# Two-layer compressed interaction network in float32: products of a field group as operations of 2048 columns, loads with 32 rows outermost

## The chip, the cores and the metric

One core of a Trainium2 chip runs the kernel. The metric is the device time in microseconds (us) of one execution; the number for a kernel is the median of its runs. In this text TensorE is also PE, VectorE DVE, ScalarE ACT, GpSimd POOL, and SyncE SP.

## The reference

The input has a batch of 512 with 32 fields of dimension 64. Everything is float32. Two layers of 128 outputs follow, each a product of all pairs of a hidden row with a field row, a matrix product over the pairs, a bias and a ReLU:

```python
def _cin(x, weights, biases):
    B, F, D = x.shape
    hidden = x
    finals = []
    for i, (w, b) in enumerate(zip(weights, biases)):
        size = w.shape[0]
        z = jnp.einsum('bhd,bfd->bhfd', hidden, x).reshape(B, hidden.shape[1] * F, D)
        y = jax.nn.relu(jnp.einsum('bcd,oc->bod', z, w) + b[None, :, None])
        if i != n_layers - 1:
            hidden, direct = (y[:, :size // 2, :], y[:, size // 2:, :])
        else:
            direct = y
        finals.append(direct)
    return jnp.concatenate(finals, axis=1).sum(-1)
```

Layer 0 has 32 x 32 pairs, layer 1 has 64 x 32 = 2048. The output is 192 sums over the 64 dimensions for each batch entry.

## The kernel before

The input is laid out as 32 rows (and 16 of them again) of N = 32768 columns, batch times dimension, so that neighbouring rows lie 128 KiB apart in memory. The kernel goes through 64 blocks of C = 512 columns. In each block, layer 0 and layer 1 are computed for all columns.

Layer 0 uses that the pair (i, j) and the pair (j, i) are the same product. `x4` holds the 32 rows four times on 128 partitions, `rot` holds four tiles with rows shifted by 0 to 15, and their product (`square`, on POOL, line 323, 2048 columns wide) gives all pairs with a shift up to 15. The pairs with a shift of 16 come from `rot16` and are one more product, `xz` (line 334).

A float32 product on PE is either "whole" (two passes' records per product) or "split": the operand is divided into a high part of type float32r (an ACT copy) and a low part (operand minus high part, on DVE or POOL), the weights likewise, and three float32r products (high with high, low weights with high, high weights with low) take its place. Layer 0 is split from block 3 on: `sqh` on ACT (line 393), `sql` on POOL (line 339), 12 products, and one for the rest (`xzs`).

Layer 1 goes by four field groups v of 8 fields ("units") and four hidden groups q. PE broadcasts the 8 fields of a group to all 128 partitions (`xb`, in PSUM, line 621). The hidden rows come from layer 0's ReLU `y0r` and are copied by DMA, each row eight times, into `hid8` (line 254, 4 DMAs a block). DVE multiplies `xb` with `hid8` in two operations of 1024 columns: `form_a` (line 529) writes hidden groups 0 and 1 to `za` in SBUF, `form_b` (line 538) writes groups 2 and 3 to `zb` in PSUM. The part in `zb` is always split: ACT writes `bh` (line 438), DVE `bl` (line 544). Of the part in `za`, three tiles of eight are split (`ah` on ACT, line 431; `al` on POOL, line 352) and five are whole. So a block has 11 split and 5 whole tiles in layer 1. Results accumulate in one PSUM bank each, of two (`y`). ACT adds up the direct rows of layer 0 eight times 64 columns (`sum0`, line 415), DVE reduces layer 1's (`sum1`, line 548).

Each engine works through its own list in an order written out by hand (`PE_ORDER`, `DVE_ORDER`, `ACT_ORDER`, `POOL_ORDER`), with semaphores between them; nothing is planned at run time. A loop body holds six blocks. Layer 0 runs two blocks ahead of layer 1 (`AHEAD = 2`). All loads are issued by SP in one queue. A round of it is `load(n + 2)`, which waits until `sql` of block n has been written (x4 and rot have two buffers), and then `copy_hidden(n)`, which waits for `relu0` of n. The source patterns of x4 and rot are

```python
rows = bass.AP(x_rows.tensor, x_rows.offset + KK * j * N, [[N, KK], [N, F], [1, N]])
rows = bass.AP(x_rows.tensor, x_rows.offset, [[0, KK], [N, F], [1, N]])
```

with KK = 4 and F = 32: the first dimension has 4 entries (its step is N for rot, line 214, and 0 for x4, line 218), the second 32.

Of the kernel before, what the change touches and what calls it, by code (L numbers as in the profile page):

```python
# [5 lines left out]
F32 = mybir.dt.float32  # L6
# [15 lines left out]
AHEAD = 2  # L38
A_TILES_SPLIT = {2: 2, 3: 1}

A_SPLIT = tuple(A_TILES_SPLIT)
A_NATIVE = tuple(v for v in range(UNITS) if A_TILES_SPLIT.get(v, 0) < 2)
# [3 lines left out]
XB_LEAD = 3  # L46
HEAD = 6
BODY = 6

PE_ORDER = (('X', 0), ('X', 1), ('A', 0), ('A', 1), ('B', 0), ('X', 2), ('B', 1), ('layer0', 0),
            ('A', 2), ('B', 2), ('X', 3), ('A', 3), ('B', 3))
PE_ORDER_FIRST = (('layer0 of 1', 0), ('A', 0), ('X', 0), ('B', 0), ('A', 1), ('X', 1), ('B', 1),
                  ('layer0', 0), ('A', 2), ('X', 2), ('B', 2), ('A', 3), ('X', 3), ('B', 3))
DVE_ORDER = (('A', 0), ('L', -1), ('B', 0), ('A', 1), ('L', 0), ('B', 1), ('A', 2), ('L', 1),
             ('B', 2), ('sum1', 0), ('A', 3), ('L', 2), ('B', 3))  # L60
ACT_ORDER = (('B', 0), ('relu0', 0), ('square_high', 0), ('B', 1), ('relu1', 0), ('sum0', 0),
             ('sum0', 1), ('xz_high', 0), ('sum0', 2), ('A', 2), ('B', 2), ('sum0', 3),
             ('sum0', 4), ('sum0', 5), ('sum0', 6), ('A', 3), ('B', 3), ('sum0', 7))
POOL_ORDER = (('square', 0), ('low_a', -1), ('xz', 0), ('square_low', 0), ('xz_low', 0),
              ('low_a', 2))
XB_RING, ZB_RING = 4, 1
Z_RING, B_RING, A_RING, SQ_RING, HID_RING, XZ_RING = 6, 4, 2, 2, 3, 3


def cin_kernel(nc: bass.Bass, x_rows, w0_near, w0_far, w1_tiles, b0, b1, out):  # L70
# [4 lines left out]

    def unit(b, v):
        return UNITS * b + v

    def units_done(b, v, past):

        return unit(b, v) + 1 + UNITS * past

    def a_splits_done(b, v, past):
        return len(A_SPLIT) * b + sum(s <= v for s in A_SPLIT) + len(A_SPLIT) * past

    assert BODY * len(A_SPLIT) % A_RING == BODY % SQ_RING == BODY % HID_RING == BODY % XZ_RING == BODY % 2 == 0
    assert all(BODY * UNITS % ring == 0 for ring in (Z_RING, B_RING, XB_RING, ZB_RING))

    ctx = ExitStack()
    with ctx:
# [3 lines left out]
        def sem(name):  # L96
            return ctx.enter_context(nc.semaphore(name))


        N_SPLIT = UNITS + len(A_SPLIT)  # L100
        w0s, rs = sb("w0s", [P, 4, P]), sb("rs", [P, P])
        w0h, w0l = sb("w0h", [P, 4, P], F32R), sb("w0l", [P, 4, P], F32R)
        w1h, w1l = sb("w1h", [P, N_SPLIT, 2, P], F32R), sb("w1l", [P, N_SPLIT, 2, P], F32R)
        w1n = sb("w1n", [P, len(A_NATIVE), 2, P])
# [5 lines left out]
        x4 = sb("x4", [P, 2, C])  # L110
        rot = sb("rot", [P, 2, 4, C])
        rot16 = sb("rot16", [P, 2, C])


        xz, xzs = sb("xz", [P, C]), sb("xzs", [P, XZ_RING, C], F32R)

        sqh, sql = sb("sqh", [P, SQ_RING, 4, C], F32R), sb("sql", [P, SQ_RING, 4, C], F32R)

        za = sb("za", [P, Z_RING, 2, C])
        bh, bl = sb("bh", [P, B_RING, 2, C], F32R), sb("bl", [P, B_RING, 2, C], F32R)  # L120
        ah, al = sb("ah", [P, A_RING, 2, C], F32R), sb("al", [P, A_RING, 2, C], F32R)

        y0r, y1r = sb("y0r", [P, C]), sb("y1r", [P, C])
        hid8 = sb("hid8", [P, HID_RING, QUARTERS, C])
# [3 lines left out]
        xb = ctx.enter_context(nc.psum_tensor("xb", [P, XB_RING, C], F32))  # L128
        zb = ctx.enter_context(nc.psum_tensor("zb", [P, ZB_RING, 2, C], F32))


        w1raw = za[:, 0:2].rearrange("p r k (c o) -> p (r k c) o", o=P).rearrange(
            "p (v h k) o -> p v h k o", h=2, k=2)
        w0a = za[:, 2, 0, :].rearrange("p (j o) -> p j o", j=4)
        w0b = za[:, 2, 1, :].rearrange("p (j o) -> p j o", j=4)
        ra, rb = za[:, 3, 1, 0:P], za[:, 3, 1, P:2 * P]
        picks = hid8[:, HID_RING - 1, 0]
# [34 lines left out]

        def xb_of(b, v):
            return xb[:, unit(b, v) % XB_RING]

        def y1_of(b):

            return y[:, b % 2, :]

        def y0_of(n):  # L180

            return y[:, 1 if n == 1 else (n - 1) % 2, :]

        def zb_of(b, v):
            return zb[:, unit(b, v) % ZB_RING]
# [9 lines left out]
        def squares_done(n, past):  # L195

            return n + 1 - SQUARES_DVE + past

        def splits0_done(n, past):

            return n + 1 - NATIVE0 + past
# [5 lines left out]
        def _(sp):  # L207
            def load(n, past):

                cols = bass.ds(n * C + C * past, C)  # L210

                def load_rot(j, s_in=s_rot_in[n % 2]):

                    rows = bass.AP(x_rows.tensor, x_rows.offset + KK * j * N, [[N, KK], [N, F], [1, N]])
                    sp.dma_start(rot[:, n % 2, j, :], rows[:, :, cols]).then_inc(s_in, 16)  # L215

                def load_x4():
                    rows = bass.AP(x_rows.tensor, x_rows.offset, [[0, KK], [N, F], [1, N]])
                    sp.dma_start(x4[:, n % 2, :], rows[:, :, cols]).then_inc(s_x4_in[n % 2], 16)  # L219

                def load_rot16():
                    for row in (F, 3 * F):
                        sp.dma_start(rot16[row:row + F, n % 2, :],  # L223
                                     x_rows[16:16 + F, cols]).then_inc(s_rot16_in[n % 2], 16)

                if n < 2:
                    load_x4()

                    for j in range(2):
                        load_rot(j, s_first_rot_in if n == 0 else s_rot_in[n])  # L230
                    if n == 0:
                        sp.wait_ge(s_ones, 1)
                    load_rot16()
                    load_rot(2)
                    load_rot(3)
                    return
                if n - 2 < NATIVE0:
                    sp.wait_ge(s_square_used, n - 1)
                else:
                    sp.wait_ge(s_square_low, splits0_done(n - 2, past))  # L240
                for j in range(4):
                    load_rot(j)
                sp.wait_ge(s_xz, n - 1 + past)
                load_x4()
                load_rot16()

            def copy_hidden(n, past):


                sp.wait_ge(s_relu0, n + 1 + past)  # L250
                for q in range(QUARTERS):
                    s_in = (s_hid_a_in, s_hid_b_in)[q // 2][n % 2]
                    copies = y0r[q * H:(q + 1) * H, :].unsqueeze(1).broadcast_to([H, G, C])
                    sp.dma_start(hid8[:, n % HID_RING, q, :], copies).then_inc(s_in, 16)  # L254

            load(0, 0)
            for raw, w in ((ra, w0_near), (rb, w0_far)):
                rows = bass.AP(w.tensor, w.offset + 512 * P, [[0, KK], [P, F], [1, P]])
                sp.dma_start(raw, rows).then_inc(s_wr_in, 16)
# [15 lines left out]
            def iteration(b, past):  # L275
# [5 lines left out]
                if n + 2 <= LAST:  # L281
                    load(n + 2, past)
# [434 lines left out]
```

## Time and profile before

| | us |
|---|---|
| median of 3 runs (1177.87 to 1180.94) | 1179.16 |
| the profiled execution | 1179.82 |
| its span in the trace | 1177.8 |
| PE busy in the span | 1065.0 (90%) |
| DVE busy | 962.7 (82%) |
| POOL busy | 963.4 (82%) |
| ACT busy | 748.0 (64%) |

The span runs from the first to the last instruction that the profiler shows. Busy times are of one engine; PE's are modelled at their ends, as matmuls are pipelined. DMA moved 162.08 MB, 138 GB/s on average, nearly all of it by SP's queue, whose packets took 52.4% of the time of the 16 DMA engines. A share of 1.0 would be all 16 engines busy all the time.

### The profile page before, as it was taken

To read this page: it belongs to the slowest core of one execution; us is meant where nothing else is said; L and a number is where in the kernel's file an instruction comes from. 1 tells how busy PE (TensorE), PEld (TensorE's weight loads), DVE (VectorE), ACT (ScalarE), POOL (GpSimd) and SP (SyncE) were. 2 spreads that over 40 slices of the span, in tenths; PEclk is the share of its full clock that TensorE was granted. 3 is DMA by queue.
4 is the path that set the end of the run, shared out by engine and by line. 5 is a ranking of instruction groups with operands and counts; after the bars stand their busy time and mean duration, and the time that the engine had idled before them with its cause. 6 is when DMAs were issued, how large, how long until landed. Compare 5 with 4: busy or idle time off the path is not lost.

```text
span 1177.8 us, 15148 instructions
## 1 busy us (share of the span) xinstructions
PE 1065.0 (90%) x3843; PEld 731.5 (62%) x3843; DVE 962.7 (82%) x853; ACT 748.0 (64%) x1671; POOL 963.4 (82%) x386
## 2 busy tenths in 40 slices
PE   6479989999898998999999898999998998999998
PEld 2246666666666666666666666666665676666665
DVE  2557898888888888888889789888879888889888
ACT  1255676576676676676576576667667667667664
POOL 1177988888988888988888888888888898898872
PEclk8779999999999999999999999999999999999999
DMA  4454565554554555555565455455455455455542
GB/s 128 124 147 128 150 152 136 145 152 133 142 149 136 138 153 135 140 150 134 139 154 147 129 149 146 134 147 150 131 143 152 131 147 148 131 145 154 132 76 47
DMA packets 87395, 162.08 MB, mean 138 GB/s; under 512 B 7880, under 2 KB 9192, under 8 KB 87208
## 3 DMA queue, kind: packets, MB, share of 16 engines
q1 hardware_dynamic: 86296, 161.02, 52.4%
q10 hardware_dynamic: 1040, 0.51, 0.2%
q14 instruction: 51, 0.42, 0.1%
q8 instruction: 8, 0.13, 0.0%
HBM read 93.96 MB, written 0.39 MB: 80 GB/s over the span
## 4 chain that ended last, share of the span: by engine, by line
POOL 48%; issue 17%; SPq 15%; DMA 14%; DVE 3%; POOLq 1%; PE 0%; ACT 0%; ACTq 0%; DVEq 0%
POOL sql L339 18%; POOL rot L323 11%; DMA x<-x_rows 11%; POOL al L352 10%; SPq L215 8%; POOL xz L334 5%; POOL xzs L346 4%; SPq L254 2%; SPq L223 2%; SPq L219 2%; DMA hid<-y0r 2%; DVE bl L544 1%; DVE za L529 1%; DMA za<-w_far 1%; DMA rot<-x_rows 1%
## 5 line engine op out<-in xcount | busy, mean ns | idle before, releaser
L438 ACT ACTIVATE bh<-zb 128x1024 fp32r<-128x1024 f32 x256 | 261.4, 1021 | 368.9 <-DVE zb L538 365.5
L529 DVE TENSOR_TENSOR za<-xb,hid 128x1024 f32<-128x1024 f32 x256 | 311.3, 1216 | 151.8 <-DMA hid<-y0r 151.8
L339 POOL TENSOR_TENSOR sql<-rot,sqh 128x2048 fp32r<-128x2048 f32 x61 | 279.6, 4584 | 104.0 <-ACT sqh L393 104.0
L538 DVE TENSOR_TENSOR zb<-xb,hid 128x1024 f32<-128x1024 f32 x256 | 315.5, 1232 | 14.5 <-DVE bl L544 2.2
L544 DVE TENSOR_TENSOR bl<-zb,bh 128x1024 fp32r<-128x1024 f32 x256 | 312.7, 1221 | 14.7 <-ACT bh L438 13.9
L323 POOL TENSOR_TENSOR rot<-x,rot 128x2048 f32<-128x2048 f32 x62 | 285.7, 4608 | 35.8 <-DMA x<-x_rows 35.3
L649 PE MATMUL y<-za,w1n 128*128 128x512 f32 x640 | 300.6, 600 | 0.0
L352 POOL TENSOR_TENSOR al<-za,ah 128x1024 fp32r<-128x1024 f32 (+1 forms) x128 | 236.2, 1845 | 29.4 <-ACT ah L431 20.3
L629 PE MATMUL y<-bh,w1h 128*128 128x512 f32 x512 | 228.6, 447 | 0.0
L629 PE MATMUL y<-bh,w1l 128*128 128x512 f32 x512 | 203.9, 398 | 0.0
L649 PEld LDWEIGHTS y<-za,w1n 128*128 128x128 f32 x640 | 124.0, 194 | 106.8 <-issue 91.9
L633 PE MATMUL y<-bl,w1h 128*128 128x512 f32 x512 | 162.9, 400 | 0.1
L633 PE MATMUL y<-al,w1h 128*128 128x512 f32 x192 | 72.2, 430 | 80.0 <-POOL al L352 80.0
L415 ACT ACTIVATE y0r<-y0r 64x64 f32<-64x64 f32 x512 | 125.2, 245 | 6.1
L629 PEld LDWEIGHTS y<-bh,w1l 128*128 128x128 f32 x512 | 97.5, 191 | 34.5 <-issue 15.1
L629 PEld LDWEIGHTS y<-bh,w1h 128*128 128x128 f32 x512 | 97.4, 190 | 32.7 <-issue 15.1
L393 ACT ACTIVATE sqh<-rot 128x2048 fp32r<-128x2048 f32 x61 | 116.1, 1903 | 0.0
L633 PEld LDWEIGHTS y<-bl,w1h 128*128 128x128 f32 x512 | 98.4, 192 | 22.8 <-DVE bl L544 0.5
L431 ACT ACTIVATE ah<-za 128x1024 fp32r<-128x1024 f32 (+1 forms) x128 | 108.4, 847 | 3.7 <-DVE za L529 0.7
L334 POOL TENSOR_TENSOR xz<-x,rot 128x512 f32<-128x512 f32 x64 | 83.5, 1304 | 26.1 <-DMA rot<-x_rows 26.1
L633 PEld LDWEIGHTS y<-al,w1h 128*128 128x128 f32 x192 | 35.8, 189 | 110.7 <-POOL al L352 105.5
L629 PE MATMUL y<-ah,w1h 128*128 128x512 f32 x192 | 101.0, 526 | 0.0
(48 smaller groups left out, 1133.1 us busy)
## 6 DMA issues: line engine op xcount, KB each, us to landing
rot<-x_rows SPq DMA_DIRECT2D x256, 256.0 KB
hid<-y0r SPq DMA_DIRECT2D x256, 256.0 KB, 7.0
x<-x_rows SPq DMA_DIRECT2D x64, 256.0 KB
rot<-x_rows SPq DMA_DIRECT2D x128, 64.0 KB, 8.2
za<-w_tiles SPq DMA_DIRECT2D x1, 1024.0 KB, 8.6
za<-w_near ACTq DMA_DIRECT2D x1, 256.0 KB, 3.0
out<-sums SPq DMA_DIRECT2D x1, 256.0 KB, 2.0
za<-w_far ACTq DMA_DIRECT2D x1, 192.0 KB, 4.2
```

What stands on the lines that cost most here:

```text
L323: done(nc.gpsimd.tensor_tensor(rot[:, n % 2], x4[:, n % 2, :].unsqueeze(1).broadcast_to([P, 4, C]), rot[:, n % 2], ALU.mult), s_square, sq ...
L334: done(nc.gpsimd.tensor_tensor(xz[:, :], x4[:, n % 2, :], rot16[:, n % 2, :], ALU.mult), s_xz, n + 1 + past)
L339: done(nc.gpsimd.tensor_tensor(sql[:, n % SQ_RING], rot[:, n % 2], sqh[:, n % SQ_RING], ALU.subtract), s_square_low, splits0_done(n, past))
L352: done(nc.gpsimd.tensor_tensor(al[:, k % A_RING, 0:tiles], za[:, unit(b, v) % Z_RING, 0:tiles], ah[:, k % A_RING, 0:tiles], ALU.subtract), ...
L415: nc.scalar.activation(rows, rows, ACT.Copy, accum_out=sums0[HID:P, bass.ds(n * SB + i + SB * past, 1)]).then_inc(s_sum0, 1)
L438: nc.scalar.activation(bh[:, unit(b, v) % B_RING], zb_of(b, v), ACT.Copy).then_inc(s_b_high, 1)
L529: nc.vector.tensor_tensor(za[:, u % Z_RING], fields, hid8[:, b % HID_RING, 0:2, :], ALU.mult).then_inc(s_a, 1)
L538: nc.vector.tensor_tensor(zb_of(b, v), fields, hid8[:, b % HID_RING, 2:4, :], ALU.mult).then_inc(s_b, 1)
L544: nc.vector.tensor_tensor(bl[:, r], zb_of(b, v), bh[:, r], ALU.subtract).then_inc(s_b_low, 1)
L629: nc.tensor.matmul(y1_of(b), w[:, k_w, k, :], high[:, k, :], start=start and k == 0 and w is w1h, stop=False)
L633: last = nc.tensor.matmul(y1_of(b), w1h[:, k_w, k, :], low[:, k, :], start=False, stop=stop and k == tiles - 1)
L649: nc.tensor.matmul(y1_of(b), w1n[:, A_NATIVE.index(v), k, :], za[:, unit(b, v) % Z_RING, k, :], start=v == 0 and k == tiles, stop=False)
```

## The change

- **Loads.** The patterns of x4 and rot now begin with the 32 rows and repeat or shift them inside (partition 4f + k instead of 32k + f), and the layer 0 weights are reordered on the host to match. rot16 and its product in each block go. In their place, for every group of four blocks, `xq` (32 rows, each twice, for two blocks side by side on each half of the partitions) and `xm` (rows 16 further on every second partition) are loaded, multiplied (`rest`), split (`xq_high`, `xq_low`) and copied by four DMAs into `xs`, a ring of eight blocks.
- **Wide products.** A field group is one DVE operation of 2048 columns. Groups 1 and 3 go to `za`, groups 0 and 2 to `zb`, which fills four PSUM banks and is one buffer; `xb` has two buffers instead of four. `bh` and `bl` are operations of 2048 columns, two a block each; `ah` and `al` of 1024, two a block each.
- **Tiles.** 12 of 16 tiles are split (all of groups 0 and 2, half of 1 and 3), 4 whole.
- **Sums.** sum0 covers 128 partitions; sum1 moves from DVE to ACT: eight ReLUs of 64 columns a block out of PSUM, each with its sum. The square's high part is two ACT operations of 1024 columns.
- **Order.** Squares run three blocks ahead (`SQ_AHEAD = 3`), layer 0's products two. A loop body holds eight blocks. hid8 has two buffers instead of three. SP issues the copy of y0 ahead of the loads; the copy reads y0r rows eight apart instead of 16 neighbouring ones.

In the diff, the `iteration` functions follow each other as SP's, POOL's, ACT's and PE's; in the last two the conditions on the block number are left out (`xq_high` comes in every fourth block only).

```diff
-                    rows = bass.AP(x_rows.tensor, x_rows.offset + KK * j * N, [[N, KK], [N, F], [1, N]])
+                rows = bass.AP(x_rows.tensor, x_rows.offset + KK * j * N, [[N, F], [N, KK], [1, N]])
...
-                    rows = bass.AP(x_rows.tensor, x_rows.offset, [[0, KK], [N, F], [1, N]])
+                rows = bass.AP(x_rows.tensor, x_rows.offset, [[N, F], [0, KK], [1, N]])
...
+            def load_xq(g, past):
+                if g >= 1:
+                    sp.wait_ge(s_xql, GROUP * g + past)
+                for c in range(2):
+                    cols = bass.ds((GROUP * g + 2 * c) * C + C * past, 2 * C)
+                    rows = bass.AP(x_rows.tensor, x_rows.offset, [[N, F], [0, 2], [1, N]])
+                    sp.dma_start(xq[2 * F * c:2 * F * (c + 1)], rows[:, :, cols]).then_inc(s_xq_in, 16)
+                    sp.dma_start(xm[2 * F * c + 1:2 * F * (c + 1):2], x_rows[16:16 + F, cols]).then_inc(s_xq_in, 16)
+
+            def copy_xs(g, past):
...
+                    for part, half in ((xqh, c), (xql, 1 - c)):
+                        sp.dma_start(xs[2 * F * half:2 * F * (half + 1), first:first + 2].bitcast(F32),
+                                     part[2 * F * c:2 * F * (c + 1)].bitcast(F32)).then_inc(s_xs_in[first // 2], 16)
+
+            def copy_y0(n, past):
+                sp.wait_ge(s_relu0, n + 1 + past)
...
+                    copies = y0r[4 * (q % 2) + 2 * (q // 2):P:G, :].unsqueeze(1).broadcast_to([H, G, C])
+                    sp.dma_start(hid8[:, n % 2, q, :], copies).then_inc(s_hid_in[n % 2], 16)
...
+            def iteration(b, past):
+                n, m = b + AHEAD, b + SQ_AHEAD
+                if b % GROUP == 0 and 2 <= b // GROUP + 2 < GROUPS:
+                    load_xq(b // GROUP + 2, past)
+                if b % GROUP == 0 and 1 <= b // GROUP + 1 < GROUPS:
+                    copy_xs(b // GROUP + 1, past)
+                if 0 <= n <= LAST:
+                    copy_y0(n, past)
+                if 2 <= m + 2 <= LAST and b >= -SQ_AHEAD:
+                    load(m + 2, past)
...
+            def iteration(b, past):
+                m = b + SQ_AHEAD
+                if b >= 1:
+                    low_a(b - 1, 3, past)
+                if SQUARES_DVE <= m <= LAST:
+                    square(m, past)
+                if b >= 0:
+                    low_a(b, 1, past)
+                if b % GROUP == 2 and 1 <= b // GROUP + 2 < GROUPS:
+                    rest(b // GROUP + 2, past)
+                if b % GROUP == 3 and 1 <= b // GROUP + 2 < GROUPS:
+                    xq_low(b // GROUP + 2, past)
+                if NATIVE0 <= m <= LAST:
+                    square_low(m, past)
...
+            def sum1(b, i, past):
+                act.wait_ge(s_a_used, a_done(b, 3, past))
+                cols = slice(i * D, (i + 1) * D)
+                nc.scalar.activation(y1r[:, cols], y1_of(b)[:, cols], ACT.Relu, bias=bias1[:, :],
+                                     accum_out=sums1[:, bass.ds(b * SB + i + SB * past, 1)]).then_inc(s_sum1, 1)
...
+            def iteration(b, past):
+                    high_b(b, 0, past)
+                    high_a(b, 1, past)
+                    for i in range(SB):
+                        sum1(b - 1, i, past)
+                    square_high(m, 0, past)
+                    square_high(m, 1, past)
+                    high_b(b, 2, past)
+                    high_a(b, 3, past)
+                    xq_high(b // GROUP + 2, past)
+                    relu0(n, past)
+                    for i in range(SB):
+                        sum0(n, i, past)
...
+            def form(b, v, past):
...
+                to = za[:, v // 2] if v % 2 else zb[:, :]
+                fields = xb[:, v % 2].unsqueeze(1).broadcast_to([P, QUARTERS, C])
+                nc.vector.tensor_tensor(to, fields, hid8[:, b % 2], ALU.mult).then_inc(s_m, 1)
...
+                for v in (0, 2):
+                    form(b, v, past)
+                    form(b, v + 1, past)
+                    low_b(b, v, past)
...
+            def iteration(b, past):
+                    broadcast(b, 2, past)
+                    high_terms(b, 0, past)
+                    broadcast(b, 3, past)
+                    whole(b, 1, past)
+                    high_a(b, 1, past)
+                    low_terms(b, 0, past)
+                    layer0(n, past)
+                    low_a(b, 1, past)
+                    broadcast(b + 1, 0, past)
+                    high_terms(b, 2, past)
+                    broadcast(b + 1, 1, past)
+                    whole(b, 3, past)
+                    high_a(b, 3, past)
+                    low_terms(b, 2, past)
+                    low_a(b, 3, past)
```

## Rows read from the trace of the kernel before

**Rows 1.** Timeline of DVE: start, duration, engine, line, operation; heads of blocks 0, 1, 61, 63.
```profile
42.00 1.22 DVE L529 TENSOR_TENSOR za<-xb,hid 128x1024 f32<-128x1024 f32 x1
...
72.38 1.22 DVE L529 TENSOR_TENSOR za<-xb,hid 128x1024 f32<-128x1024 f32 x1 [4.82 <-DMA hid<-y0r]
...
1125.87 1.22 DVE L529 TENSOR_TENSOR za<-xb,hid 128x1024 f32<-128x1024 f32 x1 [3.01 <-DMA hid<-y0r]
...
1155.77 1.21 DVE L529 TENSOR_TENSOR za<-xb,hid 128x1024 f32<-128x1024 f32 x1
```

**Rows 2.** Waits: who waited for whom, us in total, times, longest.
```profile
DVE za L529 <- DMA hid<-y0r: 151.8, 61, 4.8
...
POOL sql L339 <- ACT sqh L393: 104.0, 61, 2.6
```

**Rows 3.** Timeline of SP: first load, then one round.
```profile
0.74 0.75 SPq L219 DMA_DIRECT2D x<-x_rows  x1
...
612.66 5.91 SPq L215 DMA_DIRECT2D rot<-x_rows  x4
618.76 2.37 SPq L219 DMA_DIRECT2D x<-x_rows  x1
621.33 2.89 SPq L223 DMA_DIRECT2D rot<-x_rows  x2
624.27 5.19 SPq L254 DMA_DIRECT2D hid<-y0r  x4
```

**Rows 4.** Stretches of 2 us: busy by engine, then PE clock, DMA share, GB/s.
```profile
602.00:604.00 2.00, 2.00 (x10) 1.41 (x8) 1.90 (x2) 0.00 (x0) 2.00 (x1) 1.00 0.26 99
...
608.00:610.00 2.00, 2.00 (x6) 0.89 (x5) 2.00 (x2) 1.98 (x6) 2.00 (x1) 1.00 0.86 165
610.00:612.00 2.00, 2.00 (x8) 1.15 (x7) 1.97 (x4) 1.93 (x5) 2.00 (x1) 1.00 0.95 201
```

**Rows 5.** DMA issues on the page: count, KB each, us to landing.
```profile
rot<-x_rows SPq DMA_DIRECT2D x256, 256.0 KB
...
x<-x_rows SPq DMA_DIRECT2D x64, 256.0 KB
```

**Rows 6.** Timeline of PE: two split products, then whole ones of one stretch.
```profile
600.30 0.39 PE L629 MATMUL y<-ah,w1h 128*128 128x512 f32 x1
600.53 0.39 PE L629 MATMUL y<-ah,w1l 128*128 128x512 f32 x1
...
607.73 3.59 PE L649 MATMUL y<-za,w1n 128*128 128x512 f32 x8
```

**Rows 7.** Stretch from 94 to 600 us, columns as in rows 4.
```profile
94.00:600.00 506.00, 469.38 (x1728) 327.39 (x1728) 428.63 (x375) 339.10 (x753) 441.79 (x175) 0.98 0.55 143
```

**Rows 8.** Groups by line and shape, DVE: count, busy us, mean ns, idle before.
```profile
L544 DVE TENSOR_TENSOR bl<-zb,bh 128x1024 fp32r<-128x1024 f32 x256 | 312.7, 1221 | 14.7 <-ACT bh L438 13.9
...
L498 DVE TENSOR_TENSOR w0l<-w0s,w0h 128x512 fp32r<-128x512 f32 x1 | 0.7, 683 | 0.0
```

**Rows 9.** Groups by line and shape, POOL.
```profile
L323 POOL TENSOR_TENSOR rot<-x,rot 128x2048 f32<-128x2048 f32 x62 | 285.7, 4608 | 35.8 <-DMA x<-x_rows 35.3
L339 POOL TENSOR_TENSOR sql<-rot,sqh 128x2048 fp32r<-128x2048 f32 x61 | 279.6, 4584 | 104.0 <-ACT sqh L393 104.0
...
L352 POOL TENSOR_TENSOR al<-za,ah 128x1024 fp32r<-128x1024 f32 x64 | 154.4, 2413 | 28.1 <-ACT ah L431 19.0 <-POOL xzs L346 8.6
```

**Rows 10.** Groups by line and shape, ACT.
```profile
L438 ACT ACTIVATE bh<-zb 128x1024 fp32r<-128x1024 f32 x256 | 261.4, 1021 | 368.9 <-DVE zb L538 365.5
L415 ACT ACTIVATE y0r<-y0r 64x64 f32<-64x64 f32 x512 | 125.2, 245 | 6.1
L393 ACT ACTIVATE sqh<-rot 128x2048 fp32r<-128x2048 f32 x61 | 116.1, 1903 | 0.0
L415 ACT ACTIVATION_READ_ACCUMULATOR y0r<-y0r x432 | 79.1, 183 | 0.0
...
L431 ACT ACTIVATE ah<-za 128x1024 fp32r<-128x1024 f32 x64 | 67.9, 1061 | 1.5
```

More of the change, by code:

```diff
@@ L37 @@
 QUARTERS = HID // H
[L38 to L42, printed above, removed]
+GROUP = 4
+XS_RING = 2 * GROUP
+SPLIT_TILES = tuple((v, q) for v in (0, 2) for q in range(QUARTERS)) + tuple((v, q) for v in (1, 3) for q in (2, 3))
+WHOLE_TILES = tuple((v, q) for v in (1, 3) for q in (0, 1))
+AHEAD, SQ_AHEAD = 2, 3
 NATIVE0 = 3
@@ L45 @@
 WARM_UP = 6
[L46 to L67, printed above, removed]
+FIRST, BODY, TRIPS = 3, 8, 6
 def cin_kernel(nc: bass.Bass, x_rows, w0_near, w0_far, w1_tiles, b0, b1, out):
@@ L74, in cin_kernel @@
     LAST = NB - 1
[L78 to L89, printed above, removed]
+    GROUPS = NB // GROUP
     ctx = ExitStack()
@@ L108, in cin_kernel @@
         bias0, bias1 = sb("bias0", [P, 1]), sb("bias1", [P, 1])
[L110 to L121, printed above, removed]
+        x4, rot = sb("x4", [P, 2, C]), sb("rot", [P, 2, 4, C])
@@ L180, in y0_of @@
         def y0_of(n):
[L182 to L185 removed]
+            return y[:, (n - 1) % 2, :]
         def landed(dmas, n, past):
@@ L275, in iteration @@
-            def iteration(b, past):
-                n = b + AHEAD
-                if n == 0:
-                    copy_hidden(0, 0)
-                    load(2, 0)
-                    return
-                if n + 2 <= LAST:
-                    load(n + 2, past)
-                if n <= LAST:
-                    copy_hidden(n, past)
-                if n == 1:
-                    put_wr()
+                for half in range(2):
+                    for first, w in ((1, wr_high), (F + 1, wr_low)):
+                        row = 2 * F * half + first
+                        sp.dma_start(wr[row:2 * F * half + first + F - 1:2, :].bitcast(F32),
+                                     w[0:16, :].bitcast(F32)).then_inc(s_wr_put, 16)
@@ new lines, in xq_low, with square @@
+            def xq_low(g, past):
+                pool.wait_ge(s_xqh, GROUP * (g + 1) + past)
+                nc.gpsimd.tensor_tensor(xql[:, :, :], xq[:, :, :], xqh[:, :, :], ALU.subtract).then_inc(s_xql, GROUP)
+            def square(m, past):
+                pool.wait_ge(s_x4_in[m % 2], landed(1, m, past))
+                pool.wait_ge(s_rot_in[m % 2], rot_landed(m, past))
+                nc.gpsimd.tensor_tensor(rot[:, m % 2], x4[:, m % 2, :].unsqueeze(1).broadcast_to([P, 4, C]),
+                                        rot[:, m % 2], ALU.mult).then_inc(s_sq, 1)
@@ new lines, in square_low @@
+            def square_low(m, past):
+                pool.wait_ge(s_sqh, sqh_done(m, past))
+                nc.gpsimd.tensor_tensor(sql[:, m % 2], rot[:, m % 2], sqh[:, m % 2], ALU.subtract).then_inc(s_sql, 1)
+            def low_a(b, v, past):
+                pool.wait_ge(s_ah, a_done(b, v, past))
+                nc.gpsimd.tensor_tensor(al[:, v // 2], za[:, v // 2, 2:4], ah[:, v // 2], ALU.subtract).then_inc(s_al, 1)
+            pool.wait_ge(s_pick1, 2)
+            rest(0, 0)
+            xq_low(0, 0)
@@ L374, in _ @@
             blocks(pool, iteration)
-            for name, v in POOL_ORDER:
-                if name == "low_a" and v < 0:
-                    low_a(LAST, UNITS + v, 0)
+            low_a(LAST, 3, 0)
         @block.scalar
@@ L469, in _ @@
             blocks(act, iteration)
-            relu1(LAST, 0)
+            for i in range(SB):
+                sum1(LAST, i, 0)
         @block.vector
@@ new lines, in low_terms, with whole @@
+            def low_terms(b, v, past):
+                pe.wait_ge(s_bl, b_done(b, v, past))
+                for q in range(QUARTERS):
+                    last = nc.tensor.matmul(y1_of(b), w1h[:, SPLIT_TILES.index((v, q)), :], bl[:, v // 2, q, :],
+                                            start=False, stop=False)
+                last.then_inc(s_b_used, 1)
+            def whole(b, v, past):
+                pe.wait_ge(s_m, m_done(b, v, past))
+                for q in (0, 1):
+                    nc.tensor.matmul(y1_of(b), w1n[:, WHOLE_TILES.index((v, q)), :], za[:, v // 2, q, :],
+                                     start=False, stop=False)
```

537 lines of the change are left out of this document (215 added, 322 removed).

## The prediction, made before the changed kernel was run

> **What bounds the kernel now.** I began with the page's busy shares: the fullest engine, TensorE (PE), is busy for 90% of the span, but its ends are modelled; VectorE (DVE) and GpSimd (POOL) have 82%. No compute engine is full, so I counted the time of one block of 512 columns. Block 0 begins on DVE at 42.00 us, block 1 at 72.38, block 61 at 1125.87, block 63 at 1155.77 [rows 1]: (1125.87 - 72.38) / 60 = 17.56 us a block in the steady part, and 14.95 in the last ones, once no load is left. Next the waits: at the head of 61 blocks DVE waits for the copies of hid, 151.8 us in total, 2.5 us a block; POOL waits 104.0 us for ScalarE's (ACT) high parts of the squares [rows 2]. So DVE's own work, 14.95 us, isn't the bound; the copies come late.
>
> Why they are late is in SyncE's queue and the DMA rows. One round of SP issues rot x4 (5.91 us), x (2.37), rot16 x2 (2.89) and hid x4 (5.19), one right behind the other [rows 3]. But issuing is cheap where nothing is queued: the first x of the run takes 0.75 us [rows 3]. The long issues are back-pressure. The table of 2 us stretches shows of what: for most of a block the DMA engines have a share of 0.26 and move 99 GB/s, and 0.86 to 0.95 with 165 to 201 GB/s only while hid is copied [rows 4]. 0.26 of 16 engines is 4 engines, at 25 GB/s each. The share never falls below that. So the loads of x and rot, whose source patterns begin with a dimension of 4 (lines 214 and 218), run on four engines: 5 x 256 KB [rows 5] = 1.31 MB at 99 GB/s = 13.2 us. The same four engines must also do their part of hid, whose copies take 5.19 us. 13.2 + 5.2 = 18.4, less some overlap where the other twelve run ahead: that is the 17.56. The bound is four DMA engines, and everything else waits for it.
>
> The Trainium skill ("DMA: Bandwidth & Descriptors", on why a DMA increments its semaphore by 16) says that a DMA is spread over the largest number up to 16 that divides the slowest dimension of both patterns; by that rule, the trace agrees (0.26), and patterns that begin with [N, F], 32 rows, get all 16.
>
> **DMA after.** x and rot begin with 32; rot16 goes; new are, for each four blocks, two xq loads of 256 KB, two xm of 128 KB and four xs copies of 256 KB. Per block: loads 1280 + 192 = 1472 KB = 1.51 MB, copies 1024 + 256 = 1280 KB = 1.31 MB. Bounds: all of it at the rate of the hid stretch, 201 GB/s [rows 4], is 14.0 us; with loads at four times 99 GB/s it is 3.8 + 6.5 = 10.3 us. I take 12: either end is under what the engines need below, so DMA leaves the path. DMAs issued: 9 a block and 8 each four blocks, 11 on average, as before; at 0.75 us unblocked [rows 3] that is 8.3 us. The order on SP is better too: before, copy_hidden stood behind the load of two blocks on, which waits for sql (11 us of issue ahead of it); now copy_y0 is issued first. Every fourth round the eight group DMAs (1.83 MB, 9 us at 201 GB/s) stand ahead of it; relu0 of block b+2 ends some 14 us after block b starts, and its copy is needed at 2 x 15.8 = 31.6, so 17 us are there for 9 + 6 us. A second cover to lose: load(b+5) waits for sql; its square comes 16 us later on POOL (al, square, al, sql, al), against 6.5 us of transfer.
>
> The skill warns against this change in one place (same page, "Latency and other measured facts"): loads whose rows lie a large power of two apart ran at 207 GB/s for 512 KiB and 103 for 4 MiB. Rows of x_rows lie 128 KiB apart; no row of this trace shows it beyond the 99 GB/s of four engines. By the 207 the sum would be 7.3 + 6.5 = 13.8 us and nothing changes.
>
> **TensorE.** Successive float32r products start 0.23 us apart (600.30, 600.53), and eight records of whole float32 products, two for each product, take 3.59 us including the last one's drain, 0.43 each [rows 6]. Before: 33 split products, 13 of layer 0, 4 broadcasts = 50 x 0.2285 = 11.4, and 5 whole x 0.86 = 4.3: 15.7 us. After: 12 split tiles x 3 = 36, + 13 + 4 = 53 x 0.2285 = 12.1, and 4 x 0.86 = 3.4: 15.55 us. The granted clock is 0.98 from 94 to 600 us [rows 7], which in a full PE costs 2%: 15.87.
>
> **DVE.** 512 columns take 683 ns and 1024 take 1221, so 1.05 ns a column and 0.14 us for each instruction [rows 8]; 2048 columns then cost 2.30 us. Twelve operations of 1.22 (14.7) and a reduction become six of 2.30 = 13.8 us; bounded below by 6 x 2.15 (no fixed part at all), above by 6 x 2.46 (twice the row). Six fixed parts (0.9 us) and the reduction are saved beside work that isn't the bound, so they are worth nothing directly.
>
> **POOL.** Square 4.61, sql 4.58, two al of 1024 columns at 2.41, and rest and xq_low of 1024 columns once in four blocks, 2 x 2.41 / 4 = 1.2 [rows 9]: 15.2 us, before 15.05. POOL comes right behind PE.
>
> **ACT.** ACT takes 0.82 ns a column from 1024 to 2048 columns (1061 and 1903), so bh of 2048 costs 1.02 + 0.84 = 1.86 us [rows 10]. Two bh 3.7, two ah 2.1, the square's halves 2.1, relu0 0.7, eight sum0 at 0.245 = 2.0, eight sum1, each a ReLU of 64 columns out of PSUM with its sum: not in the trace; between 0.245 (the SBUF sum) and 0.43 (with its read of the accumulator, 183 ns, in full). I take 0.30, near the row: 2.4. xq 0.3. Together 13.3 us (12.9 to 14.4).
>
> **The ring between them.** zb is one buffer now. DVE: form 0, form 1, low 0, form 2, form 3, low 2, 2.3 us each. ACT's bh of form 0 (1.86) lies beside form 1 (2.30): hidden. For bh 2, ACT comes from the sums at 7.9 and the squares at 10.0, ends bh at 11.9, and DVE wants it at 11.5: 0.4 us, within DVE's slack of 1.8. The chains that close over one block: last low product, sum1 2.4, sqh 2.1, bh 1.9, then PE's rest of the block 6.1: 12.5; or sum1, sqh, sql 4.6, al 2.4, last products 0.7: 12.2. Both are under 15.55. So what is late next is PE itself, with POOL 0.3 behind. Between 15.55 and 15.87 I take 15.8 us a block.
>
> **The sum.** Block 0 starts behind more bytes (xq and its copy stand ahead of hid; 9.3 MB are queued before hid 0 has landed: 26 to 46 us at the two rates, plus some 6 us of relu and waits) but faster: 32 to 52 us against 42.0; I take 40, and 1.5 for the first block's whole products. Then 61 blocks x 15.8 = 964; two last ones without layer 0, on DVE, 15 each = 30; from the last block's start to the end 25 (22.0 before, 1177.8 - 1155.77, plus the longer sums on ACT). 40 + 1.5 + 964 + 30 + 25 = 1060 us of span. The profiled execution took 1179.82 us against a span of 1177.8, 2.0 more: 1062 us. Its time lies 0.06% over the median of the three runs, 1179.16, so nothing is corrected. That is 10% less than before.
>
> **Rivals.**
> A, ACT's order becomes the bound: sum1 waits for the last products of the block before, and the squares and bh 2 stand behind it in order. If bh 0 and ah 1 (2.9 us) fall into the chain over POOL as well, and a sum1 costs 0.43 (+1.0), it is 12.2 + 2.9 + 1.0 = 16.1, with eight handoffs of 0.1: 16.9 us a block, 1062 + 61 x 1.1 = 1129. For it: 104 us of waits for sqh already. Against it: ACT has 2.3 us of slack, and bh 0 waits only for DVE.
> B, the slow side: sixteen engines draw no more from x_rows than four did. The copies take 6.5 us, so from (17.56 - 6.5 = 11.1 us for 1.51 MB) 136 GB/s downwards the kernel is slower than before; at 99 GB/s it is 15.2 + 6.5 = 21.7 us a block, 1062 + 63 x 5.9 = 1434. For it: no load here ran above 99 GB/s. Against it: four engines show 25 GB/s each, a level with no sign of crowding between them. The skill's 103 GB/s for rows 4 MiB apart would be this case.
> C, the loads do not spread: x and rot stay on four engines, 13.2 + 6.5 = 19.7 us a block, about 1300. It would need the spread to hang on something other than the first dimension.
>
> **Chances.** Forecast 0.80 (blocks of 15.55 to 16.4 us and a start of 32 to 50: 1037 to 1108), A 0.13, B 0.05, C 0.02. The range leaves out B, C and the slower half of A: 1036 to 1112. A measurement of this kernel tells 0.3% from no change. Faster 0.92, within 0.3% 0.02, slower 0.06.
>
> **What would show it.** The DMA share no longer rests at 0.26 but swings between high values and near nothing, and loads move well over 100 GB/s (B: they don't; C: 0.26 stays). DVE's wait for hid goes. PE's products come 0.23 us apart with hardly a gap, blocks 15.8 us apart; POOL busy over 95% of a block. DVE's 2048 columns at 2.3 us, bh at 1.86, sum1 near 0.3. I am wrong if PE waits long for al, bh or bl in every block (A), or if blocks start 17 us apart or more.

## The result, and the profile after

The changed kernel takes 1062.74 us (median of four runs, 1062.68 to 1064.16) against 1178.76 beside it: a ratio of 0.9016, 95% interval 0.9001 to 0.9032. The prediction was 1062. The profiled execution has a span of 1060.9 us (forecast 1060).

The page of the changed kernel: busy times, and the chain that ended last (the work followed back from the last instruction, at each step to what released it), with the same chain of the kernel before as the last line.

```profile
PE 1018.2 (96%) x3904; PEld 737.9 (70%) x3904; DVE 881.7 (83%) x403; ACT 830.5 (78%) x2516; POOL 947.0 (89%) x290
...
PE 89%; ACT 3%; issue 2%; SPq 2%; DMA 1%; DVE 1%; POOL 0%; ACTq 0%; DVEq 0%; POOLq 0%
...
POOL 48%; issue 17%; SPq 15%; DMA 14%; DVE 3%; POOLq 1%; PE 0%; ACT 0%; ACTq 0%; DVEq 0%
```

PE makes up 89% of the chain; DMA and SP's queue have gone from 14 and 15% to 1 and 2%. The chain before also held 48% of POOL, and by itself it would not have named four DMA engines; e1 below leaves POOL's work as it is and gains all the same. The heads of blocks 0, 1, 2, 3 and 61 on DVE, to set against [rows 1]:

```profile
45.75 2.30 DVE L470 TENSOR_TENSOR zb<-xb,hid 128x2048 f32<-128x2048 f32 x1
...
62.14 2.30 DVE L470 TENSOR_TENSOR zb<-xb,hid 128x2048 f32<-128x2048 f32 x1 [2.42 <-PE xb L531]
...
82.11 2.30 DVE L470 TENSOR_TENSOR zb<-xb,hid 128x2048 f32<-128x2048 f32 x1 [2.24 <-DMA hid<-y0r]
...
98.11 2.30 DVE L470 TENSOR_TENSOR zb<-xb,hid 128x2048 f32<-128x2048 f32 x1 [1.99 <-PE xb L531]
...
1009.56 2.30 DVE L470 TENSOR_TENSOR zb<-xb,hid 128x2048 f32<-128x2048 f32 x1 [1.09 <-PE xb L531]
```

From block 3 to 61: (1009.56 - 98.11) / 58 = 15.71 us a block, 17.51 before over the same blocks (17.56 from block 1 on). What holds DVE up at a block's head is now PE's broadcast. The waits of the whole run, to set against [rows 2]:

```profile
ACT y0r L349 <- PE y L493: 91.7, 61, 3.1
DVE bl L474 <- ACT bh L369: 76.0, 66, 4.2
...
DVE zb L470 <- PE xb L531: 58.6, 56, 2.4
...
POOL sql L287 <- ACT sqh L340: 32.0, 30, 1.6
...
DVE zb L470 <- DMA hid<-y0r: 2.2, 1, 2.2
```

DVE's wait for hid went from 151.8 us in 61 blocks to 2.2 us, once. The others wait for PE, or for each other within their slack. Stretches of 2 us, columns as in [rows 4]:

```profile
618.00:620.00 2.00, 2.00 (x11) 1.63 (x10) 1.90 (x2) 1.81 (x11) 2.00 (x2) 1.00 0.00 0
620.00:622.00 2.00, 2.00 (x8) 1.13 (x6) 2.00 (x2) 1.85 (x9) 2.00 (x2) 1.00 0.95 234
...
652.00:654.00 2.00, 2.00 (x7) 1.13 (x6) 2.00 (x2) 1.89 (x2) 2.00 (x1) 1.00 1.01 276
...
656.00:658.00 2.00, 2.00 (x11) 1.63 (x10) 1.90 (x2) 2.00 (x15) 2.00 (x2) 1.00 1.02 373
...
660.00:662.00 2.00, 2.00 (x11) 1.63 (x10) 1.01 (x1) 2.00 (x3) 2.00 (x2) 1.00 0.00 0
```

Before, the share rested at 0.26. Now it is near 1 in stretches, with up to 373 GB/s, and 0.00 in others. Over the steady part and by shape:

```profile
100.00:1000.00 900.00, 893.53 (x3493) 655.97 (x3492) 772.27 (x345) 741.92 (x2239) 863.29 (x257) 1.00 0.65 179
...
L470 DVE TENSOR_TENSOR zb<-xb,hid 128x2048 f32<-128x2048 f32 x128 | 294.4, 2300 | 68.2 <-PE xb L531 58.6 <-DMA hid<-y0r 2.2
...
L369 ACT ACTIVATE bh<-zb 128x2048 fp32r<-128x2048 f32 x128 | 242.5, 1895 | 33.8 <-DVE zb L470 14.3 <-PE y L549 13.8 <-DVE za L470 3.3
```

### The profile page after: what moved, and what is told of

The parts are those of the page before. It is cut to its first block, busy times and chain, and to the rows that moved or that the text cites. A ratio compares the mean times of both kernels' runs of the same rounds, so it can differ in the third digit from the quotient of the medians.

```text
span 1060.9 us, 15335 instructions
## 1 busy us (share of the span) xinstructions
PE 1018.2 (96%) x3904; PEld 737.9 (70%) x3904; DVE 881.7 (83%) x403; ACT 830.5 (78%) x2516; POOL 947.0 (89%) x290
## 4 chain that ended last, share of the span: by engine, by line
PE 89%; ACT 3%; issue 2%; SPq 2%; DMA 1%; DVE 1%; POOL 0%; ACTq 0%; DVEq 0%; POOLq 0%
PE y L543 21%; PE y L556 20%; PE y L563 11%; PE y L549 10%; PE y L518 10%; PE y L521 5%; PE xb L531 5%; PE y L569 5%; ACT bh L369 1%; PE y L493 1%; DMA za<-w_far 1%; ACT unused L354 1%; SPq L202 1%; DVE w1l L453 0%; SPq L172 0%
## 5 line engine op out<-in xcount | busy, mean ns | idle before, releaser
L474 DVE TENSOR_TENSOR bl<-zb,bh 128x2048 fp32r<-128x2048 f32 x128 | 292.8, 2287 | 76.0 <-ACT bh L369 76.0
L470 DVE TENSOR_TENSOR zb<-xb,hid 128x2048 f32<-128x2048 f32 x128 | 294.4, 2300 | 68.2 <-PE xb L531 58.6
L291 POOL TENSOR_TENSOR al<-za,ah 128x1024 fp32r<-128x1024 f32 x128 | 308.1, 2407 | 34.0 <-ACT ah L375 34.0
L470 DVE TENSOR_TENSOR za<-xb,hid 128x2048 f32<-128x2048 f32 x128 | 292.0, 2281 | 0.0
L369 ACT ACTIVATE bh<-zb 128x2048 fp32r<-128x2048 f32 x128 | 242.5, 1895 | 33.8 <-DVE zb L470 14.3
L362 ACT ACTIVATE y1r<-y,bias 128x64 f32<-128x64 f32 x512 | 152.5, 321 | 34.8 <-PE y L569 34.8
L375 ACT ACTIVATE ah<-za 128x1024 fp32r<-128x1024 f32 x128 | 137.8, 1076 | 15.4 <-DVE za L470 15.4
L354 ACT ACTIVATE unused<-y0r 128x64 f32<-128x64 f32 x512 | 123.8, 243 | 6.7
L340 ACT ACTIVATE sqh<-rot 128x1024 fp32r<-128x1024 f32 x122 | 124.2, 1087 | 5.7 <-POOL rot L282 5.7
L531 PE MATMUL xb<-xs,pick 128*128 128x512 f32 x256 | 100.8, 394 | 13.5 <-DVE zb L470 13.5
```

Source lines behind the costliest of these rows:

```text
L291: nc.gpsimd.tensor_tensor(al[:, v // 2], za[:, v // 2, 2:4], ah[:, v // 2], ALU.subtract).then_inc(s_al, 1)
L362: nc.scalar.activation(y1r[:, cols], y1_of(b)[:, cols], ACT.Relu, bias=bias1[:, :], accum_out=sums1[:, bass.ds(b * SB + i + SB * past, 1)] ...
L369: nc.scalar.activation(bh[:, v // 2], zb[:, :], ACT.Copy).then_inc(s_bh, 1)
L470: nc.vector.tensor_tensor(to, fields, hid8[:, b % 2], ALU.mult).then_inc(s_m, 1)
L474: nc.vector.tensor_tensor(bl[:, v // 2], zb[:, :], bh[:, v // 2], ALU.subtract).then_inc(s_bl, 1)
L531: nc.tensor.matmul(xb[:, v % 2], pick[:, v, :], xs[:, b % XS_RING, :], start=True, stop=True).then_inc(s_xb, 1)
```

## The experiments

The question was what in a change of five parts made the gain. All kernels ran beside the kernel before, which took 1179.7 to 1180.2 us in these comparisons. A time "against the changed kernel" is a difference to its 1062.74.

**The spread of the loads alone (e1), in the kernel before.**

```diff
-                    rows = bass.AP(x_rows.tensor, x_rows.offset + KK * j * N, [[N, KK], [N, F], [1, N]])
+                    rows = bass.AP(x_rows.tensor, x_rows.offset + KK * j * N, [[N, F], [N, KK], [1, N]])
...
-                    rows = bass.AP(x_rows.tensor, x_rows.offset, [[0, KK], [N, F], [1, N]])
+                    rows = bass.AP(x_rows.tensor, x_rows.offset, [[N, F], [0, KK], [1, N]])
```

> The kernel before, with only the two source patterns of x4 and rot changed so that the 32 rows are the first dimension; the layer 0 weights and the rest term keep the old partition order, so the layer 0 sums are not the reference's, while every operation keeps its size. Theory (four DMA engines are the bound of the kernel before): the DMA share no longer rests at 0.26, DVE's wait for hid goes, and a block falls from 17.56 us to what PE (15.7) and POOL (15.05 plus its idle gaps, some 0.5) need, 15.7 to 16.2 us: 1178 - 62 x 1.6 = 1079 us, 1060 to 1095. Rival (the wide operations and the new order bring the gain; the queue order with the copy of y0r behind the loads is the bound): less than a third of the gain, over 1140 us.

Measured 1042.45 us, ratio 0.8834 (0.8819 to 0.8849): more than the theory's range, and 20.3 us faster than the whole change. Its page and its steady part:

```profile
PE 1026.5 (99%) x3843; PEld 724.8 (70%) x3843; DVE 964.3 (93%) x853; ACT 755.2 (73%) x1671; POOL 965.0 (93%) x386
...
60.00:1000.00 940.00, 940.00 (x3579) 672.59 (x3577) 885.52 (x777) 705.18 (x1548) 917.71 (x359) 1.00 0.65 157
...
23.39 1.21 DVE L529 TENSOR_TENSOR za<-xb,hid 128x1024 f32<-128x1024 f32 x1
...
73.48 1.21 DVE L529 TENSOR_TENSOR za<-xb,hid 128x1024 f32<-128x1024 f32 x1
```

PE has no gap in 940 us, the clock is 1.00, and block 0 starts at 23.39 us. The last row is the head of block 3; in the kernel before it is

```profile
110.04 1.22 DVE L529 TENSOR_TENSOR za<-xb,hid 128x1024 f32<-128x1024 f32 x1 [3.36 <-DMA hid<-y0r]
```

From block 3 to 61 a block takes 15.76 us here, against 17.51 before: some 102 us of the 136.7 us by which the span is shorter (1177.8 to 1041.1). The other 36.6 us lie before block 3, which the theory had left out, and that is why its range missed. The two source patterns hold the whole steady gain: the changed kernel's 15.71 us is nearly the same, and its 20 us more are its later start: block 3 begins at 98.11 us against 73.48, of which it wins back some 5 us behind it.

**The four engines again (e2), in the changed kernel.** The diff of e1 the other way round, in the changed kernel's two lines.

> The changed kernel, with the source patterns of x4 and rot put back to a first dimension of 4 (the layer 0 sums are then not the reference's). Theory: x and rot take 13.2 us of four engines again and these also carry their part of the copies, 4 to 6.5 us, so blocks take 17.5 to 19.7 us and the kernel 1063 + 62 x (1.9 to 4.0) = 1180 to 1310 us. Rival (the order on SP and the group loads took the wait away, the spread is not needed): under 1100 us.

Measured 1385.85 us, ratio 1.1736 (1.1713 to 1.1758): slower than the kernel before, and past the theory's range. The direction is the theory's, the size is not. From block 3 (149.63 us) to 61 (1337.42) a block takes 20.48 us, with single ones between 15.6 and 24.0. Two stretches:

```profile
606.00:608.00 2.00, 2.00 (x7) 0.99 (x6) 1.90 (x2) 1.30 (x10) 0.00 (x0) 1.00 1.07 208
...
638.00:640.00 2.00, 0.00 (x0) 0.00 (x0) 0.00 (x0) 1.16 (x2) 2.00 (x2) 1.00 0.26 98
```

In the 64 us from 600 on no stretch has a share under 0.25, and from 100 to 1320 us only 15 of 610 have: the four engines hardly rest. 13.2 us of the 20.48 are x and rot; that leaves 7.3 us for the 1.51 MB of copies and group loads, 207 GB/s (an estimate), near the 201 of [rows 4]. The theory had put the group loads' 0.20 MB at nothing, and the start as well: block 3 starts 52 us later than in the changed kernel.

**The source rows of the copies (e3), in the changed kernel.**

```diff
-                    copies = y0r[4 * (q % 2) + 2 * (q // 2):P:G, :].unsqueeze(1).broadcast_to([H, G, C])
+                    copies = y0r[q * H:(q + 1) * H, :].unsqueeze(1).broadcast_to([H, G, C])
```

> The changed kernel, with the copies of y0r taken from 16 neighbouring rows each instead of rows eight apart (the hidden rows then come in another order, so the output is not the reference's). Theory (DMA is off the path): the copies land later, nearer to the 7.0 us of the kernel before than to 4.2, and the time stays within 0.3% of the changed kernel's, as 17 us are there for them. Rival (the spread of the source rows is part of the gain): over 1% slower than the changed kernel.

Measured 1074.57 us, ratio 0.9109 (0.9093 to 0.9124), 1.1% slower than the changed kernel; "within 0.3%" missed. The copies do land later (median 5.8 us against 4.2, on the pages):

```profile
hid<-y0r SPq DMA_DIRECT2D x256, 256.0 KB, 5.8
...
PE y L543 <- ACT bh L369: 11.4, 5, 2.3
...
233.19 0.50 PE L543 MATMUL y<-bh,w1h 128*128 128x512 f32 x1 [2.28 <-ACT bh L369]
...
234.67 0.63 PE L543 MATMUL y<-bh,w1l 128*128 128x512 f32 x1
235.09 0.63 PE L543 MATMUL y<-bh,w1h 128*128 128x512 f32 x1
...
234.00:236.00 2.00, 2.00 (x7) 1.57 (x6) 1.90 (x2) 2.00 (x15) 1.83 (x1) 0.55 0.94 309
```

The second row is of the waits from 200 to 1000 us; the changed kernel's is 6.5 us in 5 times. The last row has the columns of [rows 4]. So the 11.8 us of span are not a wait of DVE for the copies in each block. 4.9 us are five longer pauses of PE behind ACT. After three of the five, in which PE stood 2.3 us, the granted clock fell to 0.50 (the 1.2 GHz level) and was back at 1.00 about 3.5 us after its fall: the last rows show products 0.42 us apart instead of 0.23. A block with such a stretch takes 19.66 us against 18.07 with the pause alone, so the clock costs 3 x 1.6 = 4.8 us. In the changed kernel, whose pauses are 1.2 to 1.4 us, it stayed at 1.00. Block 0 starts 2.8 us later (48.57 us), and blocks 0 to 2 take 1.4 us less. What links the pauses to the copies is taken up at e7.

**The order on SP alone (e4), in the kernel before.**

```diff
-                if n + 2 <= LAST:
-                    load(n + 2, past)
                 if n <= LAST:
                     copy_hidden(n, past)
+                if n + 2 <= LAST:
+                    load(n + 2, past)
```

> The kernel before, with only the order on SP changed: the copy of y0r is issued ahead of the loads of two blocks on. Theory (the four engines are full whatever the order): the time stays between 1150 and 1185 us, and the DMA share still rests at 0.26. Rival (the copies stand behind 11 us of issue, and that order is the bound): a block falls to 16 us or less, under 1110 us.

Measured 1488.45 us, ratio 1.259 (1.2545 to 1.2636). Theory and rival both missed, by far. SP's waits and three stretches:

```profile
SPq L254 <- ACT y0r L409: 496.7, 63, 23.1
...
614.00:616.00 2.00, 0.00 (x0) 0.00 (x0) 0.00 (x0) 0.00 (x0) 0.00 (x0) 0.52 0.87 204
618.00:620.00 2.00, 0.00 (x0) 0.00 (x0) 0.00 (x0) 0.00 (x0) 2.00 (x1) 0.50 0.26 99
...
634.00:636.00 2.00, 2.00 (x10) 1.67 (x9) 1.78 (x2) 0.10 (x2) 2.00 (x1) 1.00 0.00 0
```

The copy waits for relu0, 496.7 us in all, and the loads stand behind it in the queue; so the four engines, which were the bound, stand idle at times (share 0.00); a block takes 22.6 us from block 3 to 61. The order that issued the long loads first kept them full. In the changed kernel SP has the same wait, and it costs nothing, since a load takes 4 us there. e1 keeps the old order and has the whole steady gain. The old order was not tried in the changed kernel, so whether the new one gains anything there is not shown.

**PE's work, less (e5) and more (e6), in the changed kernel.** In e5 `low_terms(b, 2)` does quarter 0 only; in e6 it does each quarter twice.

> The changed kernel with three of the four low products of group 2 left out on PE in each block (0.69 us of PE a block; the result is then less exact), everything else the same. Theory (PE is the bound at 15.58 us, with POOL right behind at 15.2): blocks fall to 15.2 to 15.35 us, 1062.7 - 62 x 0.3 = 1044 us, 1040 to 1050. Rival 1 (PE alone is the bound, POOL has more room than its rows show): 1062.7 - 62 x 0.69 = 1020. Rival 2 (the ring of ACT and DVE sets the pace, not PE): no change, over 1059.

Measured 1034.98 us, 27.8 less: 0.45 us a block for 0.69 taken off. From block 3 to 61 the mean falls from 15.71 to 15.26 us; POOL, at its forecast 15.2, is busy for 790.46 us of the 800 from 100 to 900 us. The floor lies where the theory put it. The total missed its range because I had counted down from 15.58, a block without a pause, and not from the mean with the pauses. Most blocks take 14.90 us, which is 15.58 less the 0.69; the mean is higher by a few longer ones, above all those with a pause of PE behind ACT (e7), 17.1 to 18.7 us. These pauses are longer here, 1.8 to 2.1 us instead of 1.2 to 1.4.

> The changed kernel with each of the four low products of group 2 done twice on PE in each block (0.91 us of PE a block; the result then has these terms twice). Theory (PE is the bound): 1062.7 + 64 x 0.91 = 1121 us, 1115 to 1127. Rival (PE has slack of its own that its modelled busy time hides): under 1100 us.

Measured 1112.71 us, 50.0 more: between theory (1115 to 1127) and rival, close to the theory. From block 3 to 61 the mean rises by 0.82 us, to 16.53. A block without a pause takes 16.47 us, 0.89 more than 15.58, so PE sets its pace. A block with a pause takes 17.1 to 17.2 us in both kernels: PE's added work fills the pause, which shrinks to 0.4 us. Together: PE sets the pace, and POOL is 0.3 to 0.45 us behind.

**The width of DVE's operations (e9), in the changed kernel.**

```diff
-                fields = xb[:, v % 2].unsqueeze(1).broadcast_to([P, QUARTERS, C])
-                nc.vector.tensor_tensor(to, fields, hid8[:, b % 2], ALU.mult).then_inc(s_m, 1)
+                fields = xb[:, v % 2].unsqueeze(1).broadcast_to([P, 2, C])
+                nc.vector.tensor_tensor(to[:, 0:2], fields, hid8[:, b % 2, 0:2], ALU.mult)
+                nc.vector.tensor_tensor(to[:, 2:4], fields, hid8[:, b % 2, 2:4], ALU.mult).then_inc(s_m, 1)
```

and `low_b` likewise.

> The changed kernel with every DVE operation of 2048 columns as two of 1024, one after the other; ACT's and POOL's operations stay. Theory (DVE has 1.7 us of slack a block, so width alone is worth nothing): DVE's work goes from 13.8 to 14.6 us, the waits move by 0.14 us each, and the time stays within 0.5% of 1062.7. Rival (the ring of form, bh and low is on the path): 6 x 0.14 = 0.84 us a block, 1115 us.

Measured 1063.85 us, ratio 0.9022 (0.9005 to 0.904): the changed kernel's 0.9016. The width of DVE's operations is worth nothing here; that of ACT's and POOL's was not varied.

**The early start (e8), in the changed kernel.** In the first rounds only, `xq_high(1, 0)` moves behind relu0 of block 0, the split of w1 and sum0, and `load(2, 0)` behind the copy of block 0.

> The changed kernel with another order in the first rounds only: ACT does relu0 of block 0, the split of the layer 1 weights and sum0 before the high part of xq of group 1, and SP issues the loads of block 2 behind the copy of y0r of block 0. Theory (the changed kernel's late start, 45.75 us against 23.4 in e1, comes from relu0 of block 0 standing behind xq of group 1, which waits 16 us for its loads): block 0 starts 8 to 10 us earlier, and the kernel takes 1050 to 1057 us. Rival (block 1 waits for the same loads anyway, and the later blocks take the gain back): within 0.3% of 1062.7 us.

Measured 1056.59 us, 6.1 less. Block 0 starts at 40.92 us, 4.8 earlier instead of 8 to 10: relu0 then waits for the rest product (8.70 us), which needs the copies of group 0.

**No loop (e7), in the changed kernel.**

```diff
-            for b in range(-SQ_AHEAD, FIRST):
+            for b in range(-SQ_AHEAD, NB):
                 iteration(b, 0)
-            with eng.Fori(0, TRIPS) as trip:
...
```

> The changed kernel without its loop: the 64 blocks are written out one after the other. Theory (each time the loop body of eight blocks begins anew, ACT stands still for 3.5 us, 98 us and each 126 us later, and PE then waits 1.3 us and issues 0.5 us late): the six gaps go and the kernel takes 6 to 11 us less, 1052 to 1057. Rival (the gap is in the data, not in the loop, or the fetching of more code costs as much): within 0.3% of 1062.7.

Measured 1055.78 us, ratio 0.8951 (0.8934 to 0.8967), 7.0 less. What it removes, in the changed kernel's trace, where the loop body begins anew (ACT, then PE):

```profile
603.29 0.24 ACT L354 ACTIVATE unused<-y0r 128x64 f32<-128x64 f32 x1
603.44 0.19 ACT L354 ACTIVATION_READ_ACCUMULATOR unused<-y0r  x1
607.04 1.88 ACT L369 ACTIVATE bh<-zb 128x2048 fp32r<-128x2048 f32 x1 [3.42 <-PE y L549]
...
607.28 0.39 PE L531 MATMUL xb<-xs,pick 128*128 128x512 f32 x1
608.97 0.51 PE L543 MATMUL y<-bh,w1h 128*128 128x512 f32 x1 [1.30 <-ACT bh L369]
```

ACT's operand zb was complete at 603.80 (its product on DVE starts at 601.50 and takes 2.30), and ACT began at 607.04. The same pause is there at all five returns to the loop's beginning, and without the loop it is gone. ACT starts 3.1 to 3.3 us after its operand is complete, and as much with less or more work on PE (e5, e6: 3.1 to 3.3 at each return), so ACT doesn't wait for PE there; in e3 it is 4.2. A cause that fits is the fetching of the loop's first instructions, which would share the DMA engines with the copies that SP issues at 601.51. That was not tested by itself. The kernel before has a loop of six blocks, and in e1 PE has no gap at its returns: ACT waits some 2.3 us for zb in each of its blocks, so a late start could hide there, which was not tested either.

**Both (e12), in the changed kernel.**

> The changed kernel without its loop and with the early start of e8 together. Theory (the two costs stand apart from each other and from PE's work): both gains add up, 1062.7 - 6 - (the gain of e7, 6 to 11) = 1046 to 1051 us. Rival (the early start is taken up again by block 2's wait for its copies): as e7 alone.

Measured 1048.15 us, ratio 0.8885 (0.8868 to 0.8901): 14.6 less, where the two alone give 6.1 and 7.0. They add up. From block 3 to 61 a block takes 15.59 us, 0.17 less than in e1; this is what the rest of the change is worth in the steady part, and the start, with block 3 at 91.61 us against 73.48, takes back more than that.

**The spread made complete (e10, e11), in the kernel before.** Beside e1's two lines, the rest term's load and the weights' order; the excerpt leaves out smaller edits that go with them:

```diff
+                        rows = bass.AP(x_rows.tensor, x_rows.offset, [[N, F], [0, 2], [1, N]])
+                        sp.dma_start(xr[row:row + 2 * F, n % 2, :], rows[:, :, cols]).then_inc(s_rot16_in[n % 2], 16)
+                        sp.dma_start(rot16[row + 1:row + 2 * F:2, n % 2, :],
+                                     x_rows[16:16 + F, cols]).then_inc(s_rot16_in[n % 2], 16)
...
+    four = np.arange(512).reshape(4, 4, 32).transpose(0, 2, 1).reshape(-1)
+    near[:512], far[:512] = near[four], far[four]
```

> The kernel before, with the spread of the loads alone made complete: x4 and rot begin with the 32 rows, the layer 0 weights are reordered on the host to match, and the rest term gets its own small load xr of the 32 rows, each twice, beside rot16 (two DMAs of 128 KB and two of 64 KB a block, all with 32 rows first); the rest products of the first three blocks use the split weights. Nothing else of the change. Theory (all of the steady gain is the spread): blocks of 15.7 us as in e1, a start some 3 to 6 us later than there, as the first rest product waits for the split weights' copies: 1045 to 1052 us, 1 to 1.7% faster than the changed kernel. Rival (two more DMAs a block and 0.26 MB more cost time on the path): over 1060 us.

Measured 1050.77 us, ratio 0.8906 (0.8894 to 0.8918), 1.1% faster than the changed kernel. Block 0 starts at 29.59 us.

e11 takes the rest products of the first three blocks from whole operands (`rs[0:2 * F, :], xz[0:2 * F, :]`, the weights in every second row).

> As e10 (the spread of the loads alone), but the rest products of the first three blocks are whole float32 products again, with weights loaded to every second row, so that block 0 need not wait for the copies of the split weights. Theory (e10's block 0 starts at 29.59 us against 23.39 in e1 for that wait alone): the start moves 4 to 6 us back and the kernel takes 1043 to 1047 us, the fastest of all that give the reference's result. Rival (the later blocks take it up, or the difference to e1 is the larger load): within 0.3% of e10's 1050.8.

Measured 1042.50 us, ratio 0.8837 (0.8818 to 0.8855), block 0 at 23.07 us. It is the fastest of all kernels here that compute the reference, 1.9% faster than the changed kernel, with the loads alone changed; the larger load costs nothing against e1.

## Why the prediction was right, point by point

- **The bound.** Four DMA engines, from a share that rests at 0.26 (of 503 stretches of 2 us from 94 to 1100 us the lowest reads 0.24): shown from both sides by e1 (0.8834) and e2 (1.1736). The rule that the prediction took from the Trainium skill ("DMA: Bandwidth & Descriptors", on why a DMA increments its semaphore by 16) was borne out: share 0.26 with 4 first, up to 1.0 with 32 first.
- **DMA after.** I took 12 us of a block; the share of 0.65 of 15.7 us is 10.2, at the lower bound of 10.3. Loads and copies together reach 373 GB/s in a stretch, with rows 128 KiB apart, so the slow side (B) had nothing in it.
- **PE.** 15.55 us a block by count; the rounds without a pause measure 15.58. The 2% for the clock did not come, it is 1.00 from 100 us on; the pauses at the loop's start, which I had not foreseen, took 1.4 to 1.7 us each eight blocks in its place. 15.8 was taken, 15.71 came.
- **DVE, POOL, ACT.** Forecast 2.30, measured 2.28 to 2.30 us; bh 1.86, measured 1.90; sum1 0.30, measured 0.29 from one to the next; POOL 15.2, which e5 ran into.
- **The step that failed is the start.** 40 us for block 0, 45.75 came; 1.5 us extra for the first blocks, but from block 0 to 3 it took 52.4 us, 5.0 above three blocks of 15.8 and 3.5 above what I allowed. I had summed bytes and rates, and not followed the order of ACT's first round, where relu0 of block 0 stands behind the high part of group 1, whose loads it does not need (e8). Of the sum, 5.8 + 3.5 us too little at the start stand against 5.0 too much in the 58 steady blocks, 0.8 in the last two and 2.9 in the tail (22.1 instead of 25): the 1060 for the span is within 1 us by luck, because errors of 9 us cancel.
- **Rival C was mis-sized.** 19.7 us a block and 1300 us; e2 has 20.5 and 1386. Two terms failed: the group loads, left out (0.20 MB, 1.0 us at 201 GB/s by estimate, which makes 20.7), and the start, kept as it was, while block 3 starts 52 us later.
- **The place of the order.** The prediction called the new order on SP better; e4 shows that in the kernel before it costs 26%. It had also looked at the change as one whole and never asked what the two patterns would do alone: PE's own count, 15.7 against 15.55 us, says that they are nearly everything.

## What to carry to other kernels

Read the DMA share's floor before the engines' busy shares: a share that rests at a fraction such as 4 of 16 can name both the bound and the dimension to change. When a large change removes a bound, run the one line that removes it alone: here the spread of the loads alone, made complete, gave 0.8837, the whole rewrite 0.9016. An order that keeps a scarce resource full may look wrong (long loads ahead of the urgent copy); change it only once the resource is no longer scarce.

## What the runs showed of the hardware beyond that

- Copies of 256 KB whose 16 source rows lie eight partitions apart land in 4.2 us, from 16 neighbouring ones in 5.8 (e3; median from issue).
- At each of the five returns of the loop over eight blocks, ACT starts 3.1 to 3.3 us after its operand is complete, in e5 and e6 too; written out, the kernel takes 7.0 us less (e7). The cause is open.
- The granted clock is 1.00 over 900 us while PE has hardly a gap, and 0.873 on average in e4. There it reads 0.52 and 0.50 (the 1.2 GHz level) in the stretches above, in which PE stood still, and 1.00 (2.4 GHz) again where PE is full. In e3 it fell to 0.50 after three of five pauses of 2.3 us, at 1.6 us each; after the changed kernel's pauses of 1.2 to 1.4 us it did not fall.
